# Moving half of the edge masks of a four-layer graph network from its first layer to its third, with new orders on every engine

## The chip, the cores and the metric

The kernel runs on one core of a Trainium2 chip. The metric is the device time of one execution in microseconds (us), the median of three runs. The engines are TensorE (PE), VectorE (DVE), ScalarE (ACT), GpSimd (POOL) and SyncE (SP), which issues most of the transfers. They run in parallel and wait for each other by semaphores alone.

## The reference

There are 32 graphs of 256 nodes with 128 features, and four layers in turn, each added to its input. Before a layer, x is normalized over its features and rectified.

```python
h = jnp.maximum(_layernorm(x, axis=-1), 0.0)
x = x + _L0_gnn_ref(h, adj, L0_gnn_W, L0_gnn_a)      # attention over adj > 0
h = jnp.maximum(_layernorm(x, axis=-1), 0.0)
x = x + _L1_gnn_ref(h, adj, L1_gnn_a0, ..., L1_gnn_a3)  # scores (h*a_r) h^T where adj == r + 1
h = jnp.maximum(_layernorm(x, axis=-1), 0.0)
x = x + _L2_gnn_ref(h, L2_gnn_adj, adj, L2_gnn_weight, L2_gnn_bias)  # sum over r of (adj == r) h W_r
h = jnp.maximum(_layernorm(x, axis=-1), 0.0)
x = x + _L3_gnn_ref(h, adj, L3_gnn_W, L3_gnn_a)      # attention, then elu
```

`adj` holds zeros and ones, and comes as int32: 256 KB for a graph. The kernel has a fast path for such inputs, and a general one behind a flag that isn't entered here.

## The kernel before, in words

A unit is one layer of one graph. `ORDER` lists the 128 units: layers 0, 1, 2 and 3 of graphs 0 to 15 (16 units each), then the same of graphs 16 to 31. A unit's work is cut into some 25 stages, and each stage stands on one engine. `pipeline` writes an engine's program: in step s it goes through a list of (stage, lag, layers) and emits the stage for unit s - lag, if that unit's layer is one of `layers`. So the list sets the order within a step, and the lag how far a stage follows. Lags of different engines are not compared with each other at run time: an engine only waits for semaphores, and its instructions run in program order. `FIRST` is layer 0, `MULTI_REL` layer 1, `RGCN_REL` layer 2, `LAST` layer 3.

The stages that matter here, with their engine and the line that the profile shows:

- ACT: `mask_edges` (L488) turns a graph's adjacency into a bf16 tile `absent`, one instruction on 512 elements per partition. `take_edgesT` (L498) copies its transpose, which PE makes in `put_edgesT`. `take_hT` (L479, L477), `exponentials_of_s` (L503), `scale_v` (L511) belong to layers 0 and 3; `elu_parts` (L550, L551, two each) to layer 3; `normalize` (L458, two instructions) and `take_mh` (L516) to layer 2; `exponentials` (L534), `upper_part` (L529), `take_pT` (L541) and `scale_hT` (L525) to layer 1.
- PE: `put_hT` (L848), `put_v` (L890, L893), `put_z` (L927 the score rows of layers 0 and 3; L919 and L921 the scores of layer 1; L914 the gather of layer 2), `put_pT` (L939), `put_o` (L969 and L972; L957 in layer 2).
- DVE: `statistics` (L608), `mean_and_variance` (L619), `take_rows` (L675), `invert_sums` (L685, L687), `residual` (L701; L695 in layer 2), `elu` (L709), `add_x` (L718, even graphs).
- POOL: `inverse_deviation` (L354), `subtract_mean` (L362), `scale_deviation` (L368), `add_bias` (L379), `add_x_odd` (L389, odd graphs).
- SP: `load_x` (L301), `load_edges` (L307), `store` (L312), in one queue and in this order within a step.

`absent` and `edgesT` have 16 places, one for each graph of a half; `edges` has 8. So graph g's mask takes the place of graph g - 16, whose last use of `absent` is in layer 1 (`scores_put`), and graph g + 8's adjacency is loaded once graph g's mask is made. In the kernel before, every mask is made in layer 0 of its own graph. `put_o` of a layer-3 unit writes a PSUM bank that `elu_parts` of an earlier unit must have read (`y_ready`); where the second half follows, that is the unit two before.

Of the kernel before, what the change touches and what calls it, by code (L numbers as in the profile page):

```python
# [8 lines left out]
B, N, D = 32, 256, 128  # L9
# [16 lines left out]
SLOTS = 8  # L26
HS = 12
XS = 12
WIDE = 16
# [8 lines left out]
          for layers in (ALL, ATTEND, GATS, MULTI_REL, RGCN_REL, NOT_LAST, FIRST, LAST)}  # L38
LAG_MAX = 13
SP_LAG = 10  # L40


def nth(layers, n):

    return COUNTS[layers][n]
# [42 lines left out]
def gat_stack(nc, x, adj, w0, a0, m0, m1, m2, m3, w2, b2, w3, a3, out):  # L88
# [10 lines left out]
    with ctx:  # L99
# [181 lines left out]
        def _(sp):  # L281
# [21 lines left out]
            def load_edges(n, layer, g):  # L303
                k = g % SLOTS
                if g + SLOTS < B:
                    sp.wait_ge(absent_ready, nth(FIRST, n))
                    sp.dma_start(edges[:, k].rearrange("p t n -> p (t n)"), adj_v[g + SLOTS]).then_inc(edges_loaded[k], 16)  # L307

# [4 lines left out]

            pipeline([(load_x, SP_LAG, FIRST), (load_edges, SP_LAG, FIRST), (store, SP_LAG + 1, LAST)])
            for k in range(SLOTS):
# [16 lines left out]
        def _(pool):  # L332
# [50 lines left out]
            def add_x_odd(n, layer, g):  # L383
                k = g % SLOTS
                if g % 2 == 1:
                    pool.wait_ge(elu_ready, nth(LAST, n))
                    if g >= SLOTS:
                        pool.wait_ge(stored[k], 16 * (g // SLOTS))
                    pool.tensor_tensor(result[:, k], expy[:, n % 4], x1[:, g % WIDE], ALU.add).then_inc(result_ready[1], 1)  # L389

            pipeline([(subtract_mean, 3, FIRST), (subtract_mean, 3, MULTI_REL), (add_bias, 4, RGCN_REL),
                      (add_x_odd, 13, LAST), (subtract_mean, 3, LAST), (inverse_deviation, 2, MULTI_REL),
                      (inverse_deviation, 2, FIRST), (scale_deviation, 3, MULTI_REL),
                      (inverse_deviation, 2, RGCN_REL), (inverse_deviation, 2, LAST),
                      (scale_deviation, 3, FIRST), (scale_deviation, 3, LAST)])

# [13 lines left out]
        def _(act):  # L410
# [71 lines left out]
            def mask_edges(n, layer, g):  # L482
                k = g % SLOTS
                act.wait_ge(edges_loaded[k], 16 * (g // SLOTS) + 16)
                if g >= WIDE:

                    act.wait_ge(scores_put, nth(MULTI_REL, UNIT[1, g - WIDE]))
                act.activation(absent[:, g % WIDE].rearrange("p t (u q) -> p t u q", u=T),  # L488
                               edges[:, k].bitcast(u32).rearrange("p t (q u) -> p t u q", u=T), ACT.Copy,
                               bias=-BIG, scale=BIG).then_inc(absent_ready, 1)  # L490
# [52 lines left out]
            def elu_parts(n, layer, g):  # L543
# [5 lines left out]
                for t in range(T):  # L549
# [3 lines left out]

            pipeline([(upper_part, 6, MULTI_REL), (scale_v, 6, LAST), (take_mh, 7, RGCN_REL),
                      (take_edgesT, 6, FIRST), (take_hT, 4, MULTI_REL), (scale_v, 6, FIRST),
                      (take_pT, 8, MULTI_REL), (take_hT, 4, LAST), (exponentials_of_s, 5, FIRST),
                      (normalize, 4, RGCN_REL), (take_hT, 4, FIRST), (exponentials_of_s, 5, LAST),
                      (elu_parts, 9, LAST), (mask_edges, 4, FIRST), (scale_hT, 4, MULTI_REL),
                      (exponentials, 6, MULTI_REL)])

# [23 lines left out]
        def _(dve):  # L584
# [135 lines left out]
            pipeline([(invert_sums, 10, FIRST), (mean_and_variance, 1, RGCN_REL),  # L720
                      (statistics, 0, RGCN_REL), (invert_sums, 10, LAST), (mean_and_variance, 1, FIRST),
                      (take_z, 7, MULTI_REL), (residual, 10, FIRST), (rectify, 3, MULTI_REL),
                      (mean_and_variance, 1, MULTI_REL), (take_rows, 7, FIRST), (residual, 10, RGCN_REL),
                      (mean_and_variance, 1, LAST), (invert_sums, 10, MULTI_REL),
                      (minus_mean, 2, RGCN_REL), (statistics, 0, MULTI_REL), (residual, 10, MULTI_REL),
                      (statistics, 0, LAST), (elu, 12, LAST), (add_x, 13, LAST), (take_rows, 7, LAST),
                      (statistics, 0, FIRST)])

# [93 lines left out]
        def _(pe):  # L822
# [120 lines left out]
            def put_o(n, layer, g):  # L943
# [15 lines left out]
                else:  # L959
# [7 lines left out]
                    for t in range(T):  # L967
# [7 lines left out]

            pipeline([(put_o, 8, LAST), (put_o, 8, FIRST), (put_z, 6, RGCN_REL), (put_z, 5, MULTI_REL),
                      (put_o, 8, RGCN_REL), (put_edgesT, 5, FIRST), (put_hT, 3, MULTI_REL),
                      (put_z, 5, FIRST), (put_pT, 7, MULTI_REL), (put_v, 4, FIRST), (put_o, 8, MULTI_REL),
                      (put_hT, 3, FIRST), (put_hT, 3, LAST), (put_v, 4, LAST), (put_z, 5, LAST)])

# [94 lines left out]
```

## Time and profile before

| | |
|---|---|
| median of 3 runs | 293.67 us (293.42 to 294.1) |
| profiled execution | 293.83 us, of which the span of the trace is 292.0 us |
| busy in the span | PE 276.5, ACT 257.4, DVE 251.2, POOL 237.4 us |
| instructions | PE 2250, DVE 1211, ACT 850, POOL 382 |
| mean granted TensorE clock | 0.996 of full speed |

Matmuls are pipelined, and their recorded spans overlap; how fast PE really goes is read from the starts of the same instruction in following steps. Layer 2 of the first half lies at about 90 to 113 us of the span, the handover from layer 3 of the first half to layer 0 of the second at about 135 to 165 us.

### The profile page before, as it was taken

Reading aid. Unit: us, or ns where it says so; the run is one execution under the profiler, and the core shown is the slowest. Engines: PE = TensorE matmul, PEld = TensorE weight load, DVE = VectorE, ACT = ScalarE, POOL = GpSimd, SP = SyncE. Lnnn points to the kernel's source line nnn. Section 1 sums busy time; section 2 is a strip of 40 time slices with the busy share of each in tenths; the row PEclk is TensorE's granted clock in tenths of the full one; section 3 lists DMA queues with packets and bytes.
Section 4 is the critical chain, followed back from the end, with each engine's and each line's share of the span. In section 5 each row is a group of like instructions: output and inputs, shape, how many; then the busy total and the mean of one; then the engine's idle time right before and its main releaser. Section 6 shows DMA issues by size and latency. Waiting matters only on the chain.

```text
span 292.0 us, 8093 instructions
## 1 busy us (share of the span) xinstructions
PE 276.5 (95%) x2250; PEld 257.6 (88%) x2250; DVE 251.2 (86%) x1211; ACT 257.4 (88%) x850; POOL 237.4 (81%) x382
## 2 busy tenths in 40 slices
PE   1899999999999999999899999999999999999991
PEld 1799998899889999999878999989888999999991
DVE  2689998998988767999998799999898886799995
ACT  3799998899998887897999889799999988789993
POOL 6999875777657999999999887768765699999932
PEclk9999999999999999999999999999999999999998
DMA  7935554500000000012121470000000000001123
GB/s 198 324 80 185 179 169 142 137 28 1 2 0 3 0 2 3 2 36 75 36 75 37 125 276 2 3 0 2 1 2 1 3 0 0 2 4 37 56 90 113
DMA packets 15950, 17.79 MB, mean 61 GB/s; under 512 B 2720, under 2 KB 11808, under 8 KB 15904
## 3 DMA queue, kind: packets, MB, share of 16 engines
q1 hardware_dynamic: 15488, 17.18, 18.5%
q8 instruction: 20, 0.33, 0.4%
q14 instruction: 26, 0.21, 0.2%
q10 hardware_dynamic: 416, 0.07, 0.1%
HBM read 13.05 MB, written 4.19 MB: 59 GB/s over the span
## 4 chain that ended last, share of the span: by engine, by line
PE 77%; DVE 10%; ACT 7%; issue 2%; DMA 2%; POOL 1%; SPq 0%; ACTq 0%; DVEq 0%; POOLq 0%
PE bank L972 23%; PE bank L914 9%; PE bank L919 9%; PE bank L890 7%; PE bank L848 6%; PE bank L957 5%; PE bank L939 5%; PE bank L927 4%; PE bank L969 3%; DVE pT L675 3%; PE bank L921 2%; DVE expy L709 2%; PE bank L874 2%; DVE result L718 2%; DMA edges<-in_adj 2%
## 5 line engine op out<-in xcount | busy, mean ns | idle before, releaser
L354 POOL TENSOR_TENSOR rs<-mv,minus_half 128x2 f32<-128x2 f32 x128 | 92.5, 723 | 41.4 <-DVE mv L619 41.2
L972 PE MATMUL bank<-val,pT 128*128 128x129 f32 x512 | 74.6, 275 | 0.0
L972 PEld LDWEIGHTS bank<-val,pT 128*128 128x128 f32 x512 | 67.8, 193 | 0.0
L368 POOL TENSOR_TENSOR h<-h,rs 128x256 f32<-128x256 f32 x96 | 59.7, 621 | 0.2
L675 DVE SCALAR_TENSOR_TENSOR pT<-bank,val,edgesT 128x256 f32<-128x256 f32 x128 | 55.0, 470 | 1.9 <-issue 1.0
L608 DVE BATCH_NORM_STATS2 st<-x 128x6 f32<-128x128 f32 x192 | 43.5, 267 | 0.0
L511 ACT ACTIVATE val<-bank,val 128x128 f32<-128x128 f32 x128 | 42.4, 406 | 0.1
L890 PE MATMUL bank<-w_gat,hT 128*128 128x131 f32 x256 | 41.0, 284 | 0.6 <-ACT hT L479 0.6
L848 PE MATMUL bank<-ident,h 128*128 128x128 f32 x192 | 38.2, 281 | 1.9 <-POOL h L368 1.5
L362 POOL TENSOR_TENSOR h<-x,mv 128x256 f32<-128x256 f32 x64 | 39.7, 621 | 0.0
L969 PE MATMUL bank<-ident,vsum 128*128 128x128 f32 x128 | 35.5, 277 | 1.4 <-DVE x L701 0.8
L890 PEld LDWEIGHTS bank<-w_gat,hT 128*128 128x128 f32 x256 | 34.4, 194 | 2.6 <-issue 1.4
L919 PE MATMUL bank<-hT,haT 128*128 128x256 f32 x128 | 36.5, 380 | 0.0
L619 DVE BATCH_NORM_AGGREGATE mv<-st 128x2 f32<-128x9 f32 x256 | 33.0, 170 | 1.3
L972 PE MATMUL bank<-h,pT 128*128 128x129 f32 x256 | 33.9, 275 | 0.0
L914 PE MATMUL bank<-edgesT,h 128*128 128x256 f32 x128 | 32.9, 380 | 0.0
L479 ACT ACTIVATE hT<-bank 128x256 f32<-128x256 f32 x64 | 27.4, 429 | 6.0 <-PE bank L848 5.7
L659 DVE CUSTOM_DVE_ANT_0 neg_s<-bank,upper 128x256 f32<-128x256 f32 x64 | 24.6, 422 | 9.2 <-ACT upper L529 8.7
L972 PEld LDWEIGHTS bank<-h,pT 128*128 128x128 f32 x256 | 31.3, 191 | 0.1
L534 ACT ACTIVATE prob<-neg_s,neg_max 128x256 f32<-128x256 f32 x64 | 29.4, 518 | 1.9 <-DVE neg_max L659 1.9
L848 PEld LDWEIGHTS bank<-ident,h 128*128 128x128 f32 x192 | 24.6, 150 | 5.5 <-POOL h L368 1.6
L550 ACT ACTIVATE expy<-bank,rinv 128x128 f32<-128x128 f32 x64 | 26.0, 410 | 2.9 <-DVE rinv L687 2.5
(84 smaller groups left out, 661.5 us busy)
## 6 DMA issues: line engine op xcount, KB each, us to landing
edges<-in_adj SPq DMA_DIRECT2D x32, 256.0 KB, 3.7
xin<-in_x SPq DMA_DIRECT2D x32, 128.0 KB, 2.7
out_x<-result SPq DMA_DIRECT2D x32, 128.0 KB, 1.7
w_rel<-in_L_gnn_weight SPq DMA_DIRECT2D x1, 256.0 KB, 2.9
w_gat<-in_L_gnn_W ACTq DMA_DIRECT2D x1, 64.0 KB, 2.6
w_gat<-in_L_gnn_W SPq DMA_DIRECT2D x1, 64.0 KB, 3.4
a_rel<-in_L_gnn_a SPq DMA_DIRECT2D x4, 0.5 KB, 3.4
bias<-in_L_gnn_bias SPq DMA_DIRECT2D x1, 64.0 KB, 3.1
```

Source lines behind the costliest of these rows:

```text
L354: pool.tensor_tensor(rs[:, g % WIDE], mv[:, g % WIDE, :, 1], minus_half[:, :], ALU.pow).then_inc(rs_ready, 1)
L362: pool.tensor_tensor(h[:, n % HS, :, 0:D], xin[:, g % XS] if layer == 0 else x1[:, g % WIDE], mv[:, g % WIDE, :, 0:1].to_broadcast([P, T, ...
L368: pool.tensor_tensor(h[:, n % HS, :, 0:D], h[:, n % HS, :, 0:D], rs[:, g % WIDE, :].rearrange("p (t o) -> p t o", o=1).to_broadcast([P, T, ...
L511: last = act.activation(val[:, k, t, 0:D], bank_v(n)[:, t, 0:D], ACT.Copy, scale=val[:, k, t, D:D + 1])
L608: last = dve.bn_stats(st[:, g % WIDE, t, 0:6], src[:, t])
L675: last = dve.scalar_tensor_tensor(pT[:, n % 4, u], bank_z(n)[:, 0], val[:, k, u, D + 2:D + 3], edgesT[:, g % WIDE, u], ALU.max, ALU.mult)
L848: last = pe.transpose(bank_x(n)[:, t * P:(t + 1) * P], h[:, n % HS, t, 0:D], ident[:, :])
L890: last = pe.matmul(bank_v(n)[:, t], hT[:, n % 4, t * P:(t + 1) * P], w_gat[layer // 3][:, 0:D + 3], start=True, stop=True)
L914: last = pe.matmul(z[:, 0], h[:, n % HS, u, 0:D], edgesT[:, g % WIDE, u], start=(u == 0), stop=(u == T - 1))
L919: pe.matmul(z[:, t], haT[:, n % 4, t * P:(t + 1) * P], hT[:, n % 4], start=True, stop=False, skip_group_check=True)
L969: pe.matmul(bank_o(n)[:, t, 0:D], vsum[:, k:k + 1].to_broadcast([P, P]), ident[:, :], start=True, stop=False, is_transpose=True, skip_grou ...
L972: last = pe.matmul(bank_o(n)[:, t], pT[:, n % 4, u, t * P:(t + 1) * P], values[:, u], start=(u == 0 and layer == 1), stop=(u == T - 1), sk ...
```

## The change

The masks of graphs 16 to 31 are no longer made in layer 0 of their own graphs, but in layer 2 of graphs 0 to 15, one a unit: graph g's unit makes the mask of graph g + 16. The loads of edges go with them: SP issues those of graphs 24 to 31 in layer 2 of graphs 0 to 7. `put_edgesT` waits for the mask by graph number. Nothing is added or removed: there are still 32 masks and 32 loads of edges. Besides, all engines' lists are written in another order, with other lags, and `LAG_MAX` is 15.

```diff
 def load_edges(n, layer, g):
     k = g % SLOTS
-    if g + SLOTS < B:
-        sp.wait_ge(absent_ready, nth(FIRST, n))
-        sp.dma_start(edges[:, k]..., adj_v[g + SLOTS]).then_inc(edges_loaded[k], 16)
+    m = g if layer == 0 else g + WIDE
+    if layer == 0 and g < WIDE or layer == 2 and m + SLOTS < B:
+        sp.wait_ge(absent_ready, m + 1)
+        sp.dma_start(edges[:, k]..., adj_v[m + SLOTS]).then_inc(edges_loaded[k], 16)
...
-pipeline([(load_x, SP_LAG, FIRST), (load_edges, SP_LAG, FIRST), (store, SP_LAG + 1, LAST)])
+pipeline([(load_x, SP_LAG, FIRST), (load_edges, SP_LAG, FIRST), (load_edges, SP_LAG, RGCN_REL), (store, SP_LAG + 1, LAST)])
...
 def mask_edges(n, layer, g):
-    k = g % SLOTS
-    act.wait_ge(edges_loaded[k], 16 * (g // SLOTS) + 16)
-    if g >= WIDE:
-        act.wait_ge(scores_put, nth(MULTI_REL, UNIT[1, g - WIDE]))
+    if layer == 0 and g >= WIDE or layer == 2 and g + WIDE >= B:
+        return
+    if layer == 2:
+        act.wait_ge(scores_put, nth(MULTI_REL, UNIT[1, g]))
+    m = g if layer == 0 else g + WIDE
+    k = m % SLOTS
+    act.wait_ge(edges_loaded[k], 16 * (m // SLOTS) + 16)
     act.activation(absent[:, g % WIDE]..., edges[:, k]..., ACT.Copy,
                    bias=-BIG, scale=BIG).then_inc(absent_ready, 1)
...
-                      (elu_parts, 9, LAST), (mask_edges, 4, FIRST), (scale_hT, 4, MULTI_REL),
+                      (mask_edges, 5, RGCN_REL), (elu_parts, 9, LAST)])
...
-                      (statistics, 0, LAST), (elu, 12, LAST), (add_x, 13, LAST), (take_rows, 7, LAST),
+                      (statistics, 0, MULTI_REL), (add_x, 12, LAST), (take_z, 6, MULTI_REL)])
...
-pe.wait_ge(absent_ready, nth(FIRST, n))
+pe.wait_ge(absent_ready, g + 1)
```

Of the lists, ACT's has `mask_edges` with lag 5 now, once for layer 0 and once for layer 2; DVE's has `elu` ahead of `take_rows` and `add_x` with lag 12 near its end. The last pair of lines is `put_edgesT` on PE.

The first place is ACT where layer 1 of the first half ends and layer 2 begins; `h<-x,nb,rs` is `normalize`, `mhT` is `take_mh`, `prob` and `pT` are the end of layer 1. Before:

```order
L541 ACTIVATE pT<-bank 128x512
L458 ACTIVATE h<-x,nb,rs 128x128 x2
L534 ACTIVATE prob<-neg_s,neg_max 128x256 x2
L541 ACTIVATE pT<-bank 128x512
L458 ACTIVATE h<-x,nb,rs 128x128 x2
L516 ACTIVATE mhT<-bank 128x256
```

And in the changed program, from the same place:

```order
L545 ACTIVATE pT<-bank 128x512
L459 ACTIVATE h<-x,nb,rs 128x128 x2
L492 ACTIVATE absent<-edges 128x512
L538 ACTIVATE prob<-neg_s,neg_max 128x256 x2
L545 ACTIVATE pT<-bank 128x512
L459 ACTIVATE h<-x,nb,rs 128x128 x2
L520 ACTIVATE mhT<-bank 128x256
L492 ACTIVATE absent<-edges 128x512
```

A mask now follows each unit's other work; from here on the sequence is `normalize`, `take_mh`, mask, until the last two masks stand behind `take_hT` of the first two units of layer 3.

The second place is ACT at the handover, one step, in which `expy` and `relu_y` are `elu_parts` of layer 3 and the rest is layer 0 of the second half. Before:

```order
L550 ACTIVATE expy<-bank,rinv 128x128
L551 ACTIVATE relu_y<-bank,rinv 128x128
L488 ACTIVATE absent<-edges 128x512
L498 ACTIVATE edgesT<-bank 128x512
L511 ACTIVATE val<-bank,val 128x128 x2
L503 ACTIVATE val<-bank 128x2x3
L479 ACTIVATE hT,hsum<-bank 128x256
```

And in the changed program:

```order
L554 ACTIVATE expy<-bank,rinv 128x128
L555 ACTIVATE relu_y<-bank,rinv 128x128
L502 ACTIVATE edgesT<-bank 128x512
L507 ACTIVATE val<-bank 128x2x3
L515 ACTIVATE val<-bank,val 128x128 x2
L480 ACTIVATE hT,hsum<-bank 128x256
```

The mask is gone, and the exponentials (`val` of 2x3 elements) stand ahead of `scale_v`.

The third place is DVE in the same stretch: one step with `add_x` (`result`). Before:

```order
L685 TENSOR_SCALAR sums<-bank 128x2
L687 RECIPROCAL rinv<-sums 128x2
L619 BN_AGGR mv<-st 128x2 x2
L709 SCALAR_TENSOR_TENSOR expy<-expy,relu_y 128x256
L718 TENSOR_TENSOR result<-expy,x 128x256
L675 SCALAR_TENSOR_TENSOR pT<-bank,val,edgesT 128x256 x2
L608 BN_STATS st<-xin 128x6 x2
```

And in the changed program:

```order
L689 TENSOR_SCALAR sums<-bank 128x2
L691 RECIPROCAL rinv<-sums 128x2
L713 SCALAR_TENSOR_TENSOR expy<-expy,relu_y 128x256
L623 BN_AGGR mv<-st 128x2 x2
L679 SCALAR_TENSOR_TENSOR pT<-bank,val,edgesT 128x256 x2
L612 BN_STATS st<-xin 128x6 x2
L722 TENSOR_TENSOR result<-expy,x 128x256
```

Elu and the sum with x stood side by side; now the whole of the step's other work is between them.

## Rows read from the trace of the kernel before

**Rows 1.** Timeline of PE, layer 0: start, duration, line, tiles, [idle before].

```profile
30.42 0.27 PE L969 MATMUL bank<-ident,vsum 128*128 128x128 f32 x1
...
35.04 0.27 PE L969 MATMUL bank<-ident,vsum 128*128 128x128 f32 x1
```

**Rows 2.** Timeline of PE, layer 2 of the first half.

```profile
94.57 0.61 PE L957 MATMUL bank<-w_rel,mhT 128*128 128x128 f32 x4
...
95.88 0.61 PE L957 MATMUL bank<-w_rel,mhT 128*128 128x128 f32 x4
...
110.96 0.38 PE L848 MATMUL bank<-ident,h 128*128 128x128 f32 x2
...
111.62 1.03 PE L914 MATMUL bank<-edgesT,h 128*128 128x256 f32 x4
```

**Rows 3.** Timeline of PE, the handover and layer 0 after it.

```profile
147.93 0.32 PE L969 MATMUL bank<-ident,vsum 128*128 128x128 f32 x1
...
160.14 0.27 PE L969 MATMUL bank<-ident,vsum 128*128 128x128 f32 x1
...
175.14 0.27 PE L969 MATMUL bank<-ident,vsum 128*128 128x128 f32 x1
```

**Rows 4.** Timeline of ACT, one step of the handover.

```profile
150.76 0.77 ACT L488 ACTIVATE absent<-edges 128x512 bf16<-128x512 uint32 x1
151.32 0.70 ACT L498 ACTIVATE edgesT<-bank 128x512 f32<-128x512 bf16 x1
...
153.71 0.84 ACT L488 ACTIVATE absent<-edges 128x512 bf16<-128x512 uint32 x1
```

**Rows 5.** Waits, 138 to 175 us: us in total, times, longest.

```profile
ACT absent L488 <- DMA edges<-in_adj: 2.1, 2, 1.1
```

**Rows 6.** Timeline of SP's queue, the handover.

```profile
162.64 0.97 SPq L301 DMA_DIRECT2D xin<-in_x  x1
```

**Rows 7.** Timeline of DVE, the first residual of the second half.

```profile
157.46 0.57 DVE L701 SCALAR_TENSOR_TENSOR x<-bank,rinv,xin 128x128 f32<-128x128 f32 x2
```

**Rows 8.** Timeline of PE, waits ahead of the handover.

```profile
139.33 0.44 PE L848 MATMUL bank<-ident,h 128*128 128x128 f32 x2 [0.35 <-ACT hT L479]
...
143.19 0.32 PE L969 MATMUL bank<-ident,vsum 128*128 128x128 f32 x1 [0.54 <-ACT relu_y L551]
```

**Rows 9.** Timeline of DVE, two steps of layer 3.

```profile
138.89 0.13 DVE L685 TENSOR_SCALAR sums<-bank 128x2 f32<-128x2 f32 x1
...
139.70 0.82 DVE L718 TENSOR_TENSOR result<-expy,x 128x256 f32<-128x256 f32 x1
...
143.63 0.13 DVE L685 TENSOR_SCALAR sums<-bank 128x2 f32<-128x2 f32 x1
```

**Rows 10.** Timeline of ACT, from layer 1 to layer 2 of the first half.

```profile
88.37 0.88 ACT L458 ACTIVATE h<-x,nb,rs 128x128 f32<-128x128 f32 x2
89.14 0.91 ACT L534 ACTIVATE prob<-neg_s,neg_max 128x256 f32<-128x256 f32 x2
...
90.42 0.88 ACT L458 ACTIVATE h<-x,nb,rs 128x128 f32<-128x128 f32 x2
91.19 0.38 ACT L516 ACTIVATE mhT<-bank 128x256 f32<-128x256 f32 x1
91.45 0.60 ACT L541 ACTIVATE pT<-bank 128x512 f32<-128x512 f32 x1
```

**Rows 11.** Timeline of DVE, the end.

```profile
287.94 0.41 DVE L718 TENSOR_TENSOR result<-expy,x 128x256 f32<-128x256 f32 x1
288.28 0.71 DVE L730 TENSOR_SCALAR other<-neg_max 128x64 f32<-128x64 f32 x1
```

**Rows 12.** Timeline of PE, while the pipeline fills.

```profile
14.63 0.40 PE L927 MATMUL bank<-ident,val 128*128 128x128 f32 x2 [0.28 <-ACT val L503]
```

**Rows 13.** Timeline of POOL, the same stretch as rows 9.

```profile
139.46 0.87 POOL L354 TENSOR_TENSOR rs<-mv,minus_half 128x2 f32<-128x2 f32 x1
```

More of the change, by code:

```diff
@@ L38 @@
           for layers in (ALL, ATTEND, GATS, MULTI_REL, RGCN_REL, NOT_LAST, FIRST, LAST)}
-LAG_MAX = 13
+LAG_MAX = 15
 SP_LAG = 10
@@ L304, in load_edges @@
                 k = g % SLOTS
-                if g + SLOTS < B:
-                    sp.wait_ge(absent_ready, nth(FIRST, n))
-                    sp.dma_start(edges[:, k].rearrange("p t n -> p (t n)"), adj_v[g + SLOTS]).then_inc(edges_loaded[k], 16)
+                m = g if layer == 0 else g + WIDE
+                if layer == 0 and g < WIDE or layer == 2 and m + SLOTS < B:
+                    sp.wait_ge(absent_ready, m + 1)
+                    sp.dma_start(edges[:, k].rearrange("p t n -> p (t n)"), adj_v[m + SLOTS]).then_inc(edges_loaded[k], 16)
             def store(n, layer, g):
@@ L389, in add_x_odd @@
                     pool.tensor_tensor(result[:, k], expy[:, n % 4], x1[:, g % WIDE], ALU.add).then_inc(result_ready[1], 1)
[L391 to L395, printed above, removed]
+            pipeline([(inverse_deviation, 5, FIRST), (inverse_deviation, 5, LAST),
+                      (scale_deviation, 6, FIRST), (add_x_odd, 15, LAST), (subtract_mean, 5, FIRST),
+                      (scale_deviation, 6, MULTI_REL), (scale_deviation, 6, LAST),
+                      (inverse_deviation, 5, MULTI_REL), (inverse_deviation, 5, RGCN_REL),
+                      (add_bias, 6, RGCN_REL), (subtract_mean, 5, LAST), (subtract_mean, 5, MULTI_REL)])
             pool.wait_ge(flag_ready, 1)
@@ L552, in elu_parts @@
                 last.then_inc(y_ready, 1)
[L554 to L557, printed above, removed]
-                      (elu_parts, 9, LAST), (mask_edges, 4, FIRST), (scale_hT, 4, MULTI_REL),
-                      (exponentials, 6, MULTI_REL)])
+            pipeline([(scale_hT, 5, MULTI_REL), (mask_edges, 5, FIRST), (exponentials, 7, MULTI_REL),
+                      (take_edgesT, 6, FIRST), (upper_part, 6, MULTI_REL), (scale_v, 6, LAST),
+                      (take_hT, 4, MULTI_REL), (take_pT, 8, MULTI_REL), (take_hT, 4, LAST),
+                      (normalize, 4, RGCN_REL), (exponentials_of_s, 5, FIRST), (scale_v, 6, FIRST),
+                      (exponentials_of_s, 5, LAST), (take_hT, 4, FIRST), (take_mh, 6, RGCN_REL),
+                      (mask_edges, 5, RGCN_REL), (elu_parts, 9, LAST)])
             act.wait_ge(flag_ready, 1)
@@ L718, in add_x @@
                     dve.tensor_tensor(result[:, k], expy[:, n % 4], x1[:, g % WIDE], ALU.add).then_inc(result_ready[0], 1)
[L720 to L725, printed above, removed]
-                      (statistics, 0, LAST), (elu, 12, LAST), (add_x, 13, LAST), (take_rows, 7, LAST),
-                      (statistics, 0, FIRST)])
+            pipeline([(invert_sums, 10, LAST), (invert_sums, 10, FIRST), (mean_and_variance, 1, LAST),
+                      (mean_and_variance, 1, RGCN_REL), (elu, 12, LAST), (mean_and_variance, 1, FIRST),
+                      (take_rows, 7, LAST), (minus_mean, 2, RGCN_REL), (residual, 10, FIRST),
+                      (mean_and_variance, 1, MULTI_REL), (take_rows, 7, FIRST), (rectify, 3, MULTI_REL),
+                      (invert_sums, 10, MULTI_REL), (residual, 10, RGCN_REL), (statistics, 0, RGCN_REL),
+                      (statistics, 0, LAST), (residual, 10, MULTI_REL), (statistics, 0, FIRST),
+                      (statistics, 0, MULTI_REL), (add_x, 12, LAST), (take_z, 6, MULTI_REL)])
             dve.wait_ge(scores_taken, COUNTS[MULTI_REL][-1])
@@ L974, in put_o @@
                 last.then_inc(o_put, 1)
[L976 to L979, printed above, removed]
+            pipeline([(put_o, 8, RGCN_REL), (put_o, 8, FIRST), (put_o, 8, LAST), (put_hT, 3, MULTI_REL),
+                      (put_edgesT, 5, FIRST), (put_o, 8, MULTI_REL), (put_v, 4, FIRST),
+                      (put_z, 5, RGCN_REL), (put_hT, 3, LAST), (put_z, 5, FIRST), (put_z, 5, LAST),
+                      (put_hT, 3, FIRST), (put_z, 4, MULTI_REL), (put_pT, 6, MULTI_REL), (put_v, 4, LAST)])
             pe.wait_ge(flag_step, 2)
```

## The prediction

> **What bounds the kernel now.** I read the views in this order: the PE timeline in an undisturbed stretch, the PE timeline where one half of the graphs hands over to the next, then ACT, DVE and SP in the same stretches. A step is one turn of the pipelines, that is, one unit per stage.
>
> In layer 0 of graphs 0 to 15, PE starts the two products `put_o` at 30.42 and again two steps later at 35.04: 4.62 us for two steps, 2.31 us each [rows 1], with PE occupied throughout. That is PE's own pace. In the relation layer (layer 2) its pace is 95.88 - 94.57 = 1.31 us [rows 2]. So nearly everywhere PE sets the time, and moving ACT work changes nothing unless PE ends up waiting for it.
>
> PE falls behind its pace in one stretch. From `put_o` of the last unit but one of layer 3, graph 14, at 147.93 to that of graph 18 of layer 0 at 160.14 there are four steps in 12.21 us, 3.05 us each. The six after it, to 175.14, take 15.00 us, 2.50 us each [rows 3]. At 2.31 us these ten steps would take 23.1 us, not 27.2. ACT shows why in the first four: from one mask to the next is 153.71 - 150.76 = 2.95 us, without a gap [rows 4], because an ACT step here holds the four pieces of `elu_parts` of a layer-3 unit as well as all layer-0 work of a second-half unit. The mask is 151.32 - 150.76 = 0.56 us of that. In the six steps after, masks wait 2.1 us for edges [rows 5], and `load_x` is stuck behind the stores: a load of x goes out at 162.64 [rows 6], 4.6 us after the end of the residual that frees its slot (157.46 + 0.57, [rows 7]).
>
> A little earlier PE waits 0.35 and 0.54 us [rows 8]. There DVE sets the pace: two of its steps take 143.63 - 138.89 = 4.74 us, 2.37 each [rows 9].
>
> **The change part by part.**
>
> *Masks leave the handover.* ACT's step there falls to 2.95 - 0.56 = 2.39 us, hardly above PE's 2.31. `elu_parts` frees the bank that `put_o` two units on needs, so PE follows ACT. Four steps of 2.39 are 9.56 us instead of 12.21: **-2.65**. Who is late next is DVE: at its 2.37 it keeps up, but in two of these steps a residual of layer 0 (0.57 us, [rows 7]) comes on top, while elu and the sum with x still run. Four steps of 2.37 plus 2 x 0.57 are 10.6 us, a gain of 1.6; that is the lower bound. The upper one is PE's own pace, 12.21 - 9.24 = 3.0. I take ACT's figure, because DVE enters these steps with the rows for several products already made.
>
> *Edge loads leave the second half.* SP then issues only x between the stores there, and no mask can wait. The six steps after have 15.00 - 6 x 2.31 = 1.14 us to give back, at least nothing. I take **-0.8**, since `store` still stands ahead of `load_x` in SP's queue. The eight loads move into layer 2 of the first half, where each has its slot free eight masks before it is needed, over 10 us; SP has no stores to issue then. They cost nothing.
>
> *Masks enter layer 2.* ACT's step there is a pair of `normalize` and one `take_mh`. Where ACT runs without gaps the pair takes 91.19 - 90.42 = 0.77 and the copy 91.45 - 91.19 = 0.26 [rows 10]: 1.03 us under PE's 1.31. With 0.56 it is 1.59, and ACT sets the pace, 0.28 us a step behind PE. Walked through in the new order: the first mask goes behind the `normalize` that starts at 88.37, at 89.14, and the exponentials at 89.14 start at 89.70 [rows 10]. The last products of layer 1 that need them are in time or up to 0.4 late. ACT had a lead over PE at this point, so PE loses only about 0.8 us by the ninth unit of layer 2. From there each of the seven units left costs 0.28 to 0.30: 0.8 + 2.0 = 2.8. Against that, PE has layer-3 work to put in the gaps (two transposes and a product, 111.62 - 110.96 = 0.66 [rows 2] and 0.2 of a second transpose): 0.9 less. Then that product, which now stands behind the last gather of layer 2, waits for `take_hT` of the first layer-3 unit, and that stands on ACT behind the mask before last: some 0.7 more. Sum **+2.6**. Bounds: without the wait at the end and the head, 2.0 - 0.9 = 1.1; with nothing hidden but the gap of 0.28 in each of 16 steps, 16 x (0.56 - 0.28) = 4.5. What is queued behind a mask is the next `normalize`, and behind that the gather on PE.
>
> *Tail.* The last sum with x on DVE (0.41, at 287.94) now comes before the last elu rather than after it, and the check that ends DVE's chain starts at 288.28 [rows 11]: **-0.3**; between nothing and -0.41.
>
> *Start.* On PE the score rows now come after the next `put_v`, on ACT the exponentials before `scale_v`. While the pipeline fills that makes ACT wait for a product that it did not wait for, but it also takes away a wait like the 0.28 of PE at 14.63 [rows 12]. I take **+0.2**, bounds -0.3 to +0.6.
>
> *The other orders.* The lags of POOL, ACT and PE differ mostly by turning a step's cut point; the sequence of one unit's work stays. What really changes is DVE in layer 3: elu goes right behind the reciprocal, the sum with x to the end of the step. Its price is open. The sum takes 0.82 us at 139.70, when POOL's reciprocal root runs at 139.46 for 0.87 [rows 9, 13], and 0.41 at 287.94 [rows 11], so the two engines hold each other up by some 0.4. If the sum never waited, two steps of DVE would be 4.33 and the waits of [rows 8] would go, with what PE needs to restart about -1.3. If elu waited as much in each step, each would be 0.4 longer, over eight steps from the stretch that DVE paces on, +3.2. I take nothing: the number of such operations is the same.
>
> The Trainium skill, SBUF — State Buffer, section SBUF: two separate sides, states that a VectorE operation with two SBUF inputs and a GpSimd operation that reads SBUF exclude each other for a whole instruction. The stretched pair above agrees with it. By that rule elu and the sum, now apart, would each wait for a POOL operation of their own, which is the third rival.
>
> **Sum.** The profiled execution took 293.83 us (span 292.0 and 1.8 around it), 0.16 above the median of 293.67. -2.65 - 0.8 + 2.6 - 0.3 + 0.2 = -0.95: 292.9 for it, **292.8** against the median.
>
> **The rivals.** About 0.2% (0.6 us) is what a measurement of this kernel tells from no change.
> 1. *The forecast*, small gain, 291.8 to 293.0: 0.40.
> 2. *The wave and the handover cancel.* DVE paces the handover once ACT is freed, with the lower bound of 1.6 and 0.5 from the loads: -1.6 - 0.5 + 2.6 - 0.1 = +0.4, about 294.0. For it: [rows 9] show DVE at 2.37 without a gap just before. Range 293.1 to 294.3: 0.24.
> 3. *DVE and POOL lock each other more often* (slower). Elu waits 0.3 us for POOL in each of eight steps: +2.4 on the forecast, 295.2. It decides from 0.2 us a step on. For it: POOL has no gaps there, so any arrival meets a running instruction. Against it: before, two operations a step wait as well. 0.16.
> 4. *ACT costs in layer 2 what nothing hides* (slower): 4.5 rather than 2.6, 294.7. It decides if ACT's lead at the end of layer 1 is smaller than in [rows 10]. 0.10.
> 5. *Everything at the handover is freed*, the waits of [rows 8] too: -0.95 - 1.3, with the wave at its cheaper end, 290.8 to 291.7: 0.10.
>
> **The numbers.** Faster is 1 and 5: 0.50. Same is 2: 0.24. Slower is 3 and 4: 0.26. The range goes from 291.0 into the third case, 295.2, which leaves out less than 2 in 10; the likeliest case alone is 291.8 to 293.0.
>
> **What would show it.** In layer 2 of the first half, an ACT step of 1.6 us without gaps and PE gathers 1.6 apart instead of 1.31, with layer 3 starting 2 to 3 us later than before. In layer 2 of the second half, 1.31 as before. At the handover, `put_o` every 2.3 to 2.45 us; no wait of ACT for edges. Wrong would be: gathers still at 1.31 (the masks then cost nothing, and the time is below 291), or DVE steps above 2.5 us in layer 3 (then it is slower).

## The result and the profile after

The changed kernel takes **295.08 us** in the median of eleven executions (293.38 to 297.18), the kernel before 293.74 (293.31 to 294.51) beside it: ratio 1.0048, interval 1.0026 to 1.0070. It is slower by some 1.4 us where a gain of 0.9 was forecast; the time is just inside the range given (291.0 to 295.2), on the other side of the kernel before. The executions of the changed kernel fall into three groups, 293.4 to 293.9, 294.7 to 295.1 and 296.5 to 297.2; the profiled one, 297.18 (span 295.3), is of the last, so its profile shows more of the loss than the median.

First the place that the forecast spoke of, layer 2 of the first half. PE's timeline there, now (start, duration, line, tiles; L960 is `put_o` of layer 2, L917 the gather):

```profile
108.54 0.61 PE L960 MATMUL bank<-w_rel,mhT 128*128 128x128 f32 x4
109.17 1.13 PE L917 MATMUL bank<-edgesT,h 128*128 128x256 f32 x4
110.14 0.61 PE L960 MATMUL bank<-w_rel,mhT 128*128 128x128 f32 x4
110.77 1.13 PE L917 MATMUL bank<-edgesT,h 128*128 128x256 f32 x4
111.73 0.61 PE L960 MATMUL bank<-w_rel,mhT 128*128 128x128 f32 x4
```

A step is 110.14 - 108.54 = 1.60 us instead of the 1.31 of [rows 2]. ACT, grouped by line (busy us, mean ns of one, then the idle time before them), sets that pace:

```profile
L459 ACT ACTIVATE h<-x,nb,rs 128x128 f32<-128x128 f32 x20 | 9.4, 551 | 0.0
L492 ACT ACTIVATE absent<-edges 128x512 bf16<-128x512 uint32 x10 | 7.2, 720 | 0.0
L520 ACT ACTIVATE mhT<-bank 128x256 f32<-128x256 f32 x9 | 3.8, 427 | 0.0
```

ACT waits for nothing in 100 to 115 us. Second the handover, PE's timeline as in [rows 3] (L972 is `put_o` of layers 0 and 3):

```profile
153.93 0.27 PE L972 MATMUL bank<-ident,vsum 128*128 128x128 f32 x1
...
163.50 0.27 PE L972 MATMUL bank<-ident,vsum 128*128 128x128 f32 x1
...
177.67 0.27 PE L972 MATMUL bank<-ident,vsum 128*128 128x128 f32 x1
```

The four steps take 9.57 us (12.21 before) and the six after them 14.17 (15.00 before). Ahead of them PE waits 0.49 and 0.31 us for POOL (two rows of its timeline) where it waited for ACT in [rows 8]:

```profile
143.73 0.41 PE L851 MATMUL bank<-ident,h 128*128 128x128 f32 x2 [0.49 <-POOL h L369]
...
146.40 0.41 PE L851 MATMUL bank<-ident,h 128*128 128x128 f32 x2 [0.31 <-POOL h L369]
```

Third, where the time went: the first 24 us. PE's timeline in the changed kernel, with what it waited for in brackets (L893 and L896 are `put_v`, L930 the score rows):

```profile
12.66 0.63 PE L877 MATMUL bank<-ident_bf,absent 128*128 128x128 bf16 x4
13.53 1.21 PE L893 MATMUL bank<-w_gat,hT 128*128 128x131 f32 x4 [0.23 <-ACT hT L480]
14.54 0.63 PE L930 MATMUL bank<-ident,val 128*128 128x128 f32 x2
14.96 0.63 PE L851 MATMUL bank<-ident,h 128*128 128x128 f32 x2
15.39 0.63 PE L877 MATMUL bank<-ident_bf,absent 128*128 128x128 bf16 x4
16.25 1.21 PE L893 MATMUL bank<-w_gat,hT 128*128 128x131 f32 x4 [0.23 <-ACT hT L480]
...
18.64 0.42 PE L972 MATMUL bank<-ident,vsum 128*128 128x128 f32 x1
18.86 1.07 PE L975 MATMUL bank<-val,pT 128*128 128x129 f32 x4
...
21.90 0.38 PE L930 MATMUL bank<-ident,val 128*128 128x128 f32 x2
22.12 0.38 PE L851 MATMUL bank<-ident,h 128*128 128x128 f32 x2
```

and in the kernel before (L890 `put_v`, L927 the score rows):

```profile
12.15 0.63 PE L874 MATMUL bank<-ident_bf,absent 128*128 128x128 bf16 x4
12.58 0.61 PE L927 MATMUL bank<-ident,val 128*128 128x128 f32 x2
13.01 0.69 PE L890 MATMUL bank<-w_gat,hT 128*128 128x131 f32 x4
13.54 0.38 PE L848 MATMUL bank<-ident,h 128*128 128x128 f32 x2
```

The pair of score rows takes 14.96 - 14.54 = 0.42 us at 14.54 and 22.12 - 21.90 = 0.22 at 21.90: the same work at half and at full rate, TensorE's levels of 1.2 and 2.4 GHz. Before, the rate doubles at about 13 us; here after 21. The windows of the two traces (columns: PE, PEld, DVE, ACT and POOL busy with their instructions, granted clock, DMA) say the same in instructions. After:

```profile
18.00:20.00 2.00, 2.00 (x11) 2.00 (x11) 1.27 (x4) 1.80 (x10) 2.00 (x4) 1.00 0.00 0
```

and before:

```profile
18.00:20.00 2.00, 2.00 (x23) 1.99 (x22) 1.84 (x7) 2.00 (x9) 2.00 (x5) 1.00 0.17 28
```

PE counts as fully busy in both and issues 11 products in one and 23 in the other. The clock column reads 1.00 in both, so in this stretch the rate has to be read from the pitch.

By the starts of `put_o` (after minus before), the 3.22 us by which the profiled span grew are:

| stretch | forecast | measured |
|---|---|---|
| start and layer 0 | +0.2 | +4.5 |
| layer 0 to layer 1 | 0 (other orders) | -0.8 |
| layer 2, first half | +2.6 | +2.77 |
| layer 3 up to the handover | 0 (other orders) | -0.47 |
| handover, four steps | -2.65 | -2.64 |
| six steps after it | -0.8 | -0.83 |
| rest of the second half | 0 (other orders) | +0.52 |
| tail | -0.3 | +0.17 |

The signs that the prediction named for the masks are there: steps of 1.60 us in layer 2, 9.57 / 4 = 2.39 us a step at the handover, no wait of ACT for edges. None of them lies in the first 24 us, where this execution lost most.

### The profile page after: what moved, and what is told of

Read it like the earlier page. It is cut to its first block, busy times and chain, and to the rows that moved or that the text cites. A ratio compares the mean times of both kernels' runs of the same rounds, so it can differ in the third digit from the quotient of the medians.

```text
span 295.3 us, 8093 instructions
## 1 busy us (share of the span) xinstructions
PE 280.7 (95%) x2250; PEld 262.7 (89%) x2250; DVE 251.3 (85%) x1211; ACT 257.6 (87%) x850; POOL 239.4 (81%) x382
## 4 chain that ended last, share of the span: by engine, by line
PE 88%; POOL 5%; issue 2%; DVE 1%; ACT 1%; DVEq 0%; POOLq 0%
PE bank L975 27%; PE bank L893 10%; PE bank L917 10%; PE bank L922 9%; PE bank L851 7%; PE bank L960 5%; PE bank L942 5%; PE bank L930 5%; PE bank L972 4%; PE bank L924 2%; PE bank L877 2%; POOL h L363 2%; POOL h L369 2%; PE bank L896 1%; POOL rs L355 1%
## 5 line engine op out<-in xcount | busy, mean ns | idle before, releaser
L355 POOL TENSOR_TENSOR rs<-mv,minus_half 128x2 f32<-128x2 f32 x128 | 90.0, 703 | 36.1 <-DVE mv L623 35.8
L975 PE MATMUL bank<-val,pT 128*128 128x129 f32 x512 | 75.6, 277 | 0.0
L975 PEld LDWEIGHTS bank<-val,pT 128*128 128x128 f32 x512 | 68.7, 195 | 0.0
L612 DVE BATCH_NORM_STATS2 st<-x 128x6 f32<-128x128 f32 x192 | 45.6, 280 | 0.0
L893 PE MATMUL bank<-w_gat,hT 128*128 128x131 f32 x256 | 43.3, 294 | 1.2 <-ACT hT L480 1.0
L363 POOL TENSOR_TENSOR h<-x,mv 128x256 f32<-128x256 f32 x64 | 40.8, 638 | 2.5
L893 PEld LDWEIGHTS bank<-w_gat,hT 128*128 128x128 f32 x256 | 35.5, 200 | 2.4 <-ACT hT L480 1.4
L972 PE MATMUL bank<-ident,vsum 128*128 128x128 f32 x128 | 35.7, 279 | 0.0
L917 PE MATMUL bank<-edgesT,h 128*128 128x256 f32 x128 | 33.7, 386 | 0.1
L502 ACT ACTIVATE edgesT<-bank 128x512 f32<-128x512 bf16 x32 | 19.6, 614 | 11.5 <-PE bank L877 10.5
L459 ACT ACTIVATE h<-x,nb,rs 128x128 f32<-128x128 f32 x64 | 28.8, 515 | 0.0
```

Source lines behind the costliest of these rows:

```text
L355: pool.tensor_tensor(rs[:, g % WIDE], mv[:, g % WIDE, :, 1], minus_half[:, :], ALU.pow).then_inc(rs_ready, 1)
L363: pool.tensor_tensor(h[:, n % HS, :, 0:D], xin[:, g % XS] if layer == 0 else x1[:, g % WIDE], mv[:, g % WIDE, :, 0:1].to_broadcast([P, T, ...
L612: last = dve.bn_stats(st[:, g % WIDE, t, 0:6], src[:, t])
L893: last = pe.matmul(bank_v(n)[:, t], hT[:, n % 4, t * P:(t + 1) * P], w_gat[layer // 3][:, 0:D + 3], start=True, stop=True)
L917: last = pe.matmul(z[:, 0], h[:, n % HS, u, 0:D], edgesT[:, g % WIDE, u], start=(u == 0), stop=(u == T - 1))
L972: pe.matmul(bank_o(n)[:, t, 0:D], vsum[:, k:k + 1].to_broadcast([P, P]), ident[:, :], start=True, stop=False, is_transpose=True, skip_grou ...
```

## The experiments

Theory 1: PE's and ACT's new order of layer 0 (`put_v` ahead of the score rows, exponentials ahead of `scale_v`) makes PE pause while the pipeline fills, and it stays at half rate for longer. Rivals: the order's chain of waits itself costs, in the fill or in every unit; or the spread comes from elsewhere. "Ratio" is to the kernel before on the same chip, with its 95% interval.

| run | median us | lowest to highest | ratio |
|---|---|---|---|
| e1_start_old | 292.18 | 291.76 to 292.49 | 0.9947 (0.9934 to 0.9960) |
| e2_before_start_new | 296.02 | 294.89 to 298.19 | 1.0089 (1.0058 to 1.0119) |
| e3_after_warm | 294.47 | 292.62 to 295.25 | 1.0017 (0.9998 to 1.0035) |
| e4_before_warm | 293.28 | 292.50 to 293.81 | 0.9983 (0.9973 to 0.9993) |
| e5_masks_back | 291.77 | 291.41 to 291.99 | 0.9920 (0.9902 to 0.9938) |
| e6_half | 289.62 | 289.06 to 289.67 | 0.9844 (0.9824 to 0.9864) |
| e7_half_warm | 288.99 | 288.43 to 289.16 | 0.9826 (0.9806 to 0.9846) |
| e8_pe_only | 292.69 | 292.21 to 292.74 | 0.9948 (0.9931 to 0.9966) |
| e9_act_only | 295.76 | 293.10 to 296.89 | 1.0048 (1.0018 to 1.0077) |
| e10_four_units_old | 293.22 | 293.08 to 293.70 | 0.9973 (0.9959 to 0.9986) |
| e11_four_units_new | 293.41 | 292.42 to 296.06 | 0.9998 (0.9966 to 1.0031) |
| e12_before_dve | 294.35 | 293.79 to 294.61 | 1.0009 (0.9998 to 1.0021) |
| e13_before_pool | 293.47 | 292.99 to 294.21 | 0.9994 (0.9982 to 1.0007) |
| e14_before_pe | 293.73 | 293.19 to 294.18 | 0.9995 (0.9983 to 1.0007) |
| e15_before_act | 293.79 | 293.20 to 294.83 | 1.0002 (0.9986 to 1.0019) |
| e16_before_pe_pool | 293.49 | 293.16 to 294.34 | 0.9989 (0.9977 to 1.0001) |
| e17_orders_no_dve | 293.93 | 293.41 to 294.26 | 0.9996 (0.9986 to 1.0007) |
| e18_orders_no_pool | 293.01 | 292.50 to 293.43 | 0.9963 (0.9945 to 0.9981) |

**Both orders of layer 0, undone in the changed kernel and done alone in the kernel before.**

```diff
-(exponentials_of_s, 5, FIRST), (scale_v, 6, FIRST)          # ACT
+(scale_v, 6, FIRST), (exponentials_of_s, 5, FIRST)
-(put_v, 4, FIRST), ..., (put_z, 5, FIRST)                   # PE
+(put_z, 5, FIRST), (put_v, 4, FIRST), ...
```

> The changed kernel with the score rows of layer 0 ahead of the next product on PE and scale_v ahead of the exponentials on ACT again. Theory 1 (the new order of layer 0 makes PE pause while the pipeline fills, and in many executions it then stays at its lower clock level until about 21 us instead of 13): 292.6 to 293.3 us, with at most 1.5 us between executions, PE's transposes 0.11 us apart from about 13 us on. Rival (the slow executions come from elsewhere): 294 to 297 us, spread over 3 us, as the changed kernel.

> The kernel before with these two swaps of layer 0 alone. Theory 1: 294 to 297 us, spread 2 to 4 us between executions, and in a slow one the first put_o of layer 0 is 2 to 4 us later than before. Rival: 293.7 us and a spread of 1.2 us, as the kernel before.

Both times are on theory 1's side: 2.9 us less than the changed kernel by the medians (0.4 below the range given), 2.3 more than the kernel before. The loss is in these two lines and not in the masks. But the mechanism of the theory is not in e2's trace. In its profiled execution (295.42) PE waits 0.43 and 0.64 us for hT, yet the pair of score rows takes 14.30 - 14.08 = 0.22, full rate, about as early as in the kernel before:

```profile
13.56 0.69 PE L890 MATMUL bank<-w_gat,hT 128*128 128x131 f32 x4 [0.43 <-ACT hT L479]
14.08 0.38 PE L927 MATMUL bank<-ident,val 128*128 128x128 f32 x2
14.30 0.38 PE L848 MATMUL bank<-ident,h 128*128 128x128 f32 x2
...
15.54 0.69 PE L890 MATMUL bank<-w_gat,hT 128*128 128x131 f32 x4 [0.64 <-ACT hT L479]
```

Its first `put_o` is 0.76 us later than before (16.78 against 16.02), not 2 to 4, and by the end of layer 0 the loss is 1.3 us. So the first rival holds in part: the chain of waits costs in the fill at full rate too.

**Which of the two.** e8 undoes only PE's line of the diff above, e9 only ACT's.

> The changed kernel with only PE's order of layer 0 undone (score rows ahead of the next put_v); ACT keeps the exponentials ahead of scale_v. If PE's order alone makes the pause in the fill: the full pitch from about 12 to 13 us, and 292.0 to 292.8 as in e1_start_old. If ACT's order makes it: the rise stays at about 21 us in some executions, median 294.5 to 295.5 with the wide spread of the changed kernel. If it takes both, it lies like e1_start_old.

> The changed kernel with only ACT's order of layer 0 undone (scale_v ahead of the exponentials); PE keeps put_v ahead of the score rows. If ACT's order alone makes the pause in the fill: the full pitch from about 12 to 13 us, and 292.0 to 292.8. If PE's order makes it: the rise stays late in some executions, median 294.5 to 295.5 with a wide spread. If it takes both, it lies like e1_start_old.

PE's order makes it all: e8 has e1's ratio, and e9 that of the changed kernel, with its wide spread (its median is 0.3 above the range given).

**Fill or every unit.** The PE order is chosen by unit: `put_z` stands ahead of `put_v` for units below 4 and behind it for the others (e10), or the other way round (e11).

```diff
+def put_z_ahead(n, layer, g):
+    if n < 4:
+        put_z(n, layer, g)
...
+(put_z_ahead, 5, FIRST), (put_v, 4, FIRST), ..., (put_z_behind, 5, FIRST)
```

> The changed kernel, with the score rows ahead of the next put_v on PE for the first four units alone (layer 0 of graphs 0 to 3); all later units keep the changed order, ACT too. If PE's order costs time only while the pipeline fills (the theory): like e8_pe_only, 292.2 to 292.8, with the transposes 0.11 us apart from about 14 us on. If the order costs a little in each of the 32 units of layer 0, it stays near the changed kernel, 294.5 to 295.5.

> The opposite: the changed kernel, with put_v ahead of the score rows for the first four units alone, and the old order on PE for all later ones. If the fill alone counts: 294.5 to 295.5 and the wide spread of the changed kernel, though 28 of 32 units have the order of e8_pe_only. If the order costs in each unit: 292.2 to 293.0.

Neither side is right alone. Both medians lie between the two ranges. e10 has a narrow spread: the order costs in later units too. In e11 six executions take 292.4 to 292.8 and six 294.0 to 296.1, with only the first four units in the changed order: the fill makes the spread. In the profiled execution of e11 (292.55), of the first six, PE waits 0.43 for hT and yet runs at full rate from about 12.3 us:

```profile
12.14 0.52 PE L851 MATMUL bank<-ident,h 128*128 128x128 f32 x2
12.50 0.39 PE L877 MATMUL bank<-ident_bf,absent 128*128 128x128 bf16 x4
13.32 0.69 PE L893 MATMUL bank<-w_gat,hT 128*128 128x131 f32 x4 [0.43 <-ACT hT L480]
```

In that of e9 (295.31 us), with the same four units on PE, the rate stands at half until about 17:

```profile
15.39 0.63 PE L877 MATMUL bank<-ident_bf,absent 128*128 128x128 bf16 x4
16.25 1.19 PE L893 MATMUL bank<-w_gat,hT 128*128 128x131 f32 x4 [0.23 <-ACT hT L480]
17.26 0.31 PE L896 MATMUL bank<-hsum,w_gat 128*128 128x2 f32 x2
17.43 0.41 PE L930 MATMUL bank<-ident,val 128*128 128x128 f32 x2
```

The cost in each unit shows on PE in the full pipeline. In the changed kernel `put_v` stands behind the transposes of the mask:

```profile
33.34 0.39 PE L877 MATMUL bank<-ident_bf,absent 128*128 128x128 bf16 x4
33.56 0.67 PE L893 MATMUL bank<-w_gat,hT 128*128 128x131 f32 x4
34.06 0.28 PE L896 MATMUL bank<-hsum,w_gat 128*128 128x2 f32 x2
```

and in e8 behind the score rows:

```profile
34.36 0.39 PE L930 MATMUL bank<-ident,val 128*128 128x128 f32 x2
34.58 0.61 PE L893 MATMUL bank<-w_gat,hT 128*128 128x131 f32 x4
35.03 0.28 PE L896 MATMUL bank<-hsum,w_gat 128*128 128x2 f32 x2
```

`put_v` takes 34.06 - 33.56 = 0.50 in the one place and 35.03 - 34.58 = 0.45 in the other. No run here shows why.

**More work for PE in the first 8 us.** 14 products on constants, all of them transposes, in three places of PE's start.

```diff
+def keep_busy(count):
+    for _ in range(count):
+        pe.transpose(bank[7][:, 0:P], ident[:, :], ident[:, :])
```

> The changed kernel with 14 transposes of the identity into an unused PSUM bank on PE while it waits at the start (4 before the weight transpose, 7 after the weight products, 3 after the first transpose of h). Theory 1: PE reaches its upper level before or soon after the first product of layer 0, 290.5 to 293 us, spread under 1.5 us. Rival (the new order is slow by its chain of waits, whatever the clock): 294 us or more, first put_o of layer 0 still after 17.5 us.

> The kernel before with the same 14 transposes. Theory 1: PE's products from 8 to 13 us run at half the pitch, 291.5 to 293.2 us, the rest limited by ACT and the loads of edges in the start. Rival (the start is bound by loads and POOL, not by PE's level): 293.7 us.

Both missed on the slow side, by 1.5 us for the changed kernel, and by 0.1 for the kernel before. The products do move the rise: the rate doubles at about 10 us in the profiled execution of e3 and at 10.7 in that of e4. But the former is one of only two below 293 us (292.6 and 292.7); the other ten of e3 take 293.9 to 295.3. So transposes in the first 8 us help a little and do not remove the spread.

**The masks by themselves.** e5 is e1 with all masks and loads back in layer 0 of their own graphs.

```diff
-if layer == 0 and g >= WIDE or layer == 2 and g + WIDE >= B:
-    return
-m = g if layer == 0 else g + WIDE
+m = g
...
-(mask_edges, 5, RGCN_REL)
```

> The changed kernel with the old order of layer 0 (score rows ahead of the next put_v, scale_v ahead of the exponentials) and with all masks and edge loads back in layer 0 of their own graphs. Only the other new orders are left of the change. If the masks are what moved time in the middle (the theory): the loss in layer 2 of the first half goes (put_o pitch 1.31 us instead of 1.6, so about 2.1 us less than in e1_start_old up to 115 us), and the handover costs 3 to 4 us again, with masks of 0.56 us in ACT's step and waits for edges: about 292.5 to 294.0. Rival (the new DVE and POOL orders gave the handover's gain, not the masks): the handover keeps its gain, and with the loss in layer 2 gone the time is about 290 to 291.

The time lies between the two ranges. By the starts of `put_o` against e1, layer 2 with the step into it is 2.6 us shorter, and the handover 2.8 us longer again, close to what the theory says: its four steps take 158.66 - 146.48 = 12.18. Yet the time is no longer than e1's, and the other new orders by themselves bring 2.3 us against the kernel before. And the six steps after take 172.53 - 158.66 = 13.87, fewer than the changed kernel's 14.17, with all loads of edges among the stores. PE's timeline in e5:

```profile
146.48 0.30 PE L969 MATMUL bank<-ident,vsum 128*128 128x128 f32 x1
...
158.66 0.27 PE L969 MATMUL bank<-ident,vsum 128*128 128x128 f32 x1
...
172.53 0.27 PE L969 MATMUL bank<-ident,vsum 128*128 128x128 f32 x1
```

**Half of the masks.** e1, with the masks of graphs 16 to 23 alone in layer 2, in every second unit.

```diff
-if layer == 0 and g >= WIDE or layer == 2 and g + WIDE >= B:
+if layer == 0 and WIDE <= g < WIDE + SLOTS or layer == 2 and (g >= WIDE or g % 2):
     return
-m = g if layer == 0 else g + WIDE
+m = g if layer == 0 else WIDE + g // 2
```

> The changed kernel with the old order of layer 0, and with the masks of graphs 16 to 23 alone in layer 2 of the first half, one in every second unit; graphs 24 to 31 make theirs in their own layer 0 again, after the handover. Theory: PE's pace in layer 2 is 1.31 us and ACT's own work 1.03, so two steps have 2 x 0.28 = 0.56 us over, which is one mask; the loss in layer 2 falls from 2.1 to between 0 and 0.6, and the handover keeps its gain, since none of its four steps with elu_parts holds a mask: 289.5 to 291.0, faster than both kernels. Rival (all masks have to go, because the later ones and the loads of edges among the stores cost the same again once layer 0 of the second half runs): 0.8 to 1.5 us come back after 165 us, about 291.5 to 292.2, as with all of them moved.

> e6_half (old order of layer 0, masks of graphs 16 to 23 alone in layer 2) with 14 products of PE on constants in its waits of the first 8 us. If an earlier start of the full pitch is still worth something when the fill has no pauses: 288.7 to 289.3, as the same products brought 0.4 to the kernel before. If the fill is then bound by the chain from the first load to hT and not by PE: 289.4 to 289.8, as e6_half.

Both are inside the first range given, and faster than the kernel before by 1.6% and 1.7%. In e6's layer 2 `put_o` comes every 1.31 us, as before; against e5 it loses 0.25 us, at the step into the layer. The four steps of the handover take 155.79 - 146.43 = 9.36:

```profile
94.93 0.61 PE L961 MATMUL bank<-w_rel,mhT 128*128 128x128 f32 x4
...
96.24 0.61 PE L961 MATMUL bank<-w_rel,mhT 128*128 128x128 f32 x4
...
146.43 0.27 PE L973 MATMUL bank<-ident,vsum 128*128 128x128 f32 x1
...
155.79 0.27 PE L973 MATMUL bank<-ident,vsum 128*128 128x128 f32 x1
```

**Which of the other orders.** e12 to e15 put one engine's changed list into the kernel before (PE's and ACT's with layer 0 as before), e16 two of them; e17 and e18 are e5 with one list of before.

```diff
-... (statistics, 0, LAST), (elu, 12, LAST), (add_x, 13, LAST), ...   # e12: DVE
+... (elu, 12, LAST), (mean_and_variance, 1, FIRST), (take_rows, 7, LAST), ..., (add_x, 12, LAST), ...
```

> The kernel before with the changed DVE order alone (elu ahead of the rows, the sum with x at the end of the step). With the orders of layer 0 kept, e5_masks_back found 2.3 us in the other new orders, where the prediction put nothing. If DVE's order brings them (the sum at 0.40 us instead of 0.82, and no wait of PE for elu_parts ahead of the handover): 291.8 to 292.6. If they come from the new order of other engines, POOL's and PE's above all (the wait of 0.62 us from layer 0 to layer 1 among them): 293.4 to 294.2, as before.

> The kernel before with POOL's changed order alone. PE's wait of 0.62 us for the residual from layer 0 to layer 1 and its waits ahead of the handover are gone in e5_masks_back; the residual stands on DVE behind what POOL hands it. If POOL's order is the source: 291.8 to 292.8. If not: 293.4 to 294.3, as before.

> The kernel before with PE's changed order alone, save that the score rows of layer 0 stay ahead of the next put_v. If PE's order is the source (what feeds the next layer stands elsewhere in the step): 291.8 to 292.8. If not: 293.4 to 294.3.

> The kernel before with ACT's changed order alone, save that scale_v of layer 0 stays ahead of the exponentials and that all masks stay in layer 0. If ACT's order is the source (elu_parts at the end of its step, so that the bank of put_o is free at another time): 291.8 to 292.8. If not: 293.4 to 294.3.

> The kernel before with PE's changed order (layer 0 as before) and POOL's. If the two pieces add up and hold: the wait of 0.62 us from layer 0 to layer 1 gone and over 1 us less after the handover, 291.8 to 292.4. If part is given back in layer 3 of the second half, as in each alone: 292.8 to 293.5.

> e5_masks_back with DVE's order of before. If DVE's order counts only together with the others: 292.8 to 293.8, with the time given back in layer 3 of the second half. If it counts for nothing: 291.4 to 292.2, as e5_masks_back.

> e5_masks_back with POOL's order of before. If POOL's order is the larger piece: 292.8 to 293.8, with PE waiting ahead of the handover and in the six steps after it. If it counts for nothing: 291.4 to 292.2.

No list does it alone. PE's with POOL's brings 0.1%, not clear of no change and inside the second of the two ranges. Without DVE's nothing is left of the 0.8%, without POOL's less than half; e5 without PE's or without ACT's list was not run. By the starts of `put_o`, e5 gains 0.85 us on the kernel before from layer 0 to layer 1, 0.5 up to the handover and 1.1 in the six steps after it, and gives 0.5 back at the end. Without POOL's list (e18) 1.3 us are lost just ahead of the handover; without DVE's (e17) 1.4 in the steps after it. What DVE's order does there is seen on SP. In e5, with `add_x` a step earlier, the first load of x of this stretch goes out behind the stores at 158.75; in e17 at 161.47. SP's queue in e17 (L313 `store`, L308 `load_edges`):

```profile
139.26 22.17 SPq L313 DMA_DIRECT2D out_x<-result  x9
161.47 1.32 SPq L301 DMA_DIRECT2D xin<-in_x  x1
162.84 0.62 SPq L308 DMA_DIRECT2D edges<-in_adj  x1
```

and the mask on ACT in e17 that waits for those edges:

```profile
166.41 0.68 ACT L489 ACTIVATE absent<-edges 128x512 bf16<-128x512 uint32 x1 [2.08 <-DMA edges<-in_adj]
```

The wait of [rows 5], which the prediction put down to the loads themselves, is gone in e5 with the loads where they were: the sum with x was late, the stores with it, and the loads stood behind the stores.

## Why the prediction was wrong

In us of the kernel before (293.74 times the difference of two ratios), the 1.4 us of the change are: the other orders -2.35 (e5), the masks and loads +0.8 (e5 to e1), ACT's order of layer 0 nothing (e1 to e8), PE's order of layer 0 +2.9 (e8 to the changed kernel), of which +0.7 in units after the fourth (e8 to e10) and +2.2 in the fill (e10 to the changed kernel). By the intervals of the ratios the two small ones are known to about 0.65 us and the +2.9 to about 0.8; the masks are +0.4 by the medians, and nothing between the two profiled executions. (-0.95 from 293.67 is 292.7; the 292.8 of the prediction is 0.1 off.)

- **Start, +0.2 with bounds -0.3 to +0.6: this step failed.** It measured +2.9. The step weighed single waits of some 0.3 us on PE and ACT, as in [rows 12], at PE's full pace, and set the wait taken away against those added. It left out three things: that the waits for hT add up even at full rate (first `put_o` 0.76 us later in e2 than before, 0.2 later in e11 than in e8); that the rate at which PE runs is itself an outcome of the fill (from e9's profiled execution to the changed kernel's the rate doubles some 4.5 us later, and `put_o` of the second unit comes 22.34 - 20.28 = 2.06 later, about half); and that the order costs 0.05 us a unit in a full pipeline. The 2.2 us of the fill are a mean that is not paid each time: six executions of e11 take 292.4 to 292.8, hardly more than e8 (292.2 to 292.7).
- **The other orders, 0 with -1.3 as the gainful end: mis-sized too,** at -2.35. By luck this hid most of the first error, and it alone kept the time inside the range. The prediction looked at the sum's stretched 0.82 us on DVE, which did fall: it is 0.40 in the changed kernel in 120 to 150 us.

```profile
L713 DVE SCALAR_TENSOR_TENSOR expy<-expy,relu_y 128x256 f32<-128x256 f32 x10 | 5.9, 586 | 0.0
...
L722 DVE TENSOR_TENSOR result<-expy,x 128x256 f32<-128x256 f32 x5 | 2.0, 403 | 0.0
```

  Before, the two had means of 526 and 819 ns there. Elu rose by 0.06 us and not by 0.3, so the third rival did not come about. But it is not being apart that counts: with POOL's new order alone (e13), elu and the sum still side by side, the means are 629 and 413. And DVE's order alone gains nothing (e12). In the whole, the sum comes a step earlier and SP's stores with it (e5, e17), and PE's order takes away the wait of 0.62 us for the residual from layer 0 to layer 1 (e14, in whose trace it is gone).
- **Masks in layer 2, +2.6: right, in size and cause.** +2.77 in the profile, 2.6 between e5 and e1, at the step of 1.60 forecast and with ACT waiting for nothing from 100 to 115 us. Within it the pieces differ: 1.4 us were lost by the ninth unit (0.8 forecast) and 1.4 after it (2.0 - 0.9 + 0.7 = 1.8 forecast).
- **Masks leave the handover, -2.65: right in size, not in what sets the pace.** -2.64 in the profile. But PE does not follow ACT there: from 148 to 164 us no product of PE shows a wait, and ACT waits 0.7 us for PE. With PE's old order of layer 0 the four steps take 158.39 - 149.02 = 9.37 in e1 and 9.36 in e6, below ACT's 9.56 and close to PE's own 9.24. The changed kernel's 9.57 is that plus 0.05 a unit, so that it met ACT's figure by luck. Between e5 and e6, which have the same orders, the gain is 12.18 - 9.36 = 2.82.
- **Edge loads, -0.8: right in size (-0.83), wrong in reason.** e5 has 13.87 with the loads still there. The gain belongs to the orders, to DVE's above all (e17): -1.13, of which six units of PE's order of layer 0 (0.05 each) take 0.3 back.
- **Tail, -0.3: wrong by 0.5.** Against the last `put_o` the check starts only 0.05 us earlier (291.29, against 288.28 before). It ends some 0.6 earlier, because its first operation takes 0.18 us instead of 0.71. But the span ends with the stores, and the sum of the last graph on POOL, behind elu, moved from 288.10 to 291.44, 3.34 later where the last `put_o` is 3.05 later.

The second rival had it right that wave and handover would cancel, though not through DVE: the masks moved by themselves bring no gain (medians: 291.77 without, 292.18 with). Moving half of them brings 2.2 us (291.77 to 289.62), because only the masks of the first graphs of the second half met `elu_parts`, and layer 2 has ACT time for one mask in two steps; e6 fits this in both places.

What stays open is why one program rises early in one execution and late in the next. That the order of PE in the first four units decides whether times spread is shown (e8, e10, e11). In the thirteen profiled executions with the old order there and no added products the rate doubles between 11 and 14 us; in the four with the changed order, at about 12.3 (e11), 12.8 (e2), 17 (e9) and 21.5 (the changed kernel). That pauses of PE are the means is not shown. Up to 12 us PE has the same products in e9, e11 and the changed kernel, at starts at most 0.12 us apart, so no row up to there tells the early rise from the late ones; e11 rose ahead of a wait of 0.43, and e3 shows that work in the first 8 us doesn't settle it. The Trainium skill, TensorE: Matmul & The Clock Gate, section Part 1: The HAM clock gate, says that the gate passes half or all of the clock by how busy PE was of late. The two pitches agree with the two levels; no run here separates a pause from what PE did before it.

## What to carry to other kernels

Before an order is changed in a loop, look at its first few turns by themselves: while the pipeline fills, PE's order set whether it could stay at half rate up to 17 or 21 us rather than 14 at most, and the fill cost 2.2 us by the ratios. Move only as much work as the new place has time for: eight masks in the gaps of layer 2 cost 0.25 us and 16 cost 2.6. Read the pace from the engine that waits for nothing, even where another engine's figure fits. When a load is late, ask first what stands ahead of it in its queue.

## What was not expected of the hardware

- The same program's executions differ by up to 3.8 us (293.38 to 297.18), in three groups, and in profiled executions with the changed order of the fill the rate doubled at about 12.3 (e11), 17 (e9) and 21.5 us (the changed kernel). Of its own program's three groups, the first of these lies in the fastest, the second in the middle one and the third in the slowest.
- The granted-clock column read 1.00 while products stood at half pitch (11 products in 2 us against 23).
- `put_v` in f32 right behind four bf16 transposes took 0.50 us, and 0.45 behind f32 transposes.
- VectorE's sum with x lost half of its time, 819 to 413 ns, by a new order on GpSimd alone (e13), with no semaphore between the two operations.
